# A mixture-of-experts gather: slot numbers in bfloat16 for one comparison, products ordered by token tile, and a split of the first expert's input in two steps

## What was changed

The change makes a bfloat16 copy of the slot indices, less 257 so that each is a whole number from -256 to 255, and `one_part` becomes bfloat16; its comparison adds 257 back from a one-column tile and compares with the token's number. The gather's products are issued tile by tile, with a wait for each tile's one-hot matrix instead of for the group's. The first expert's input is split in two pieces of columns: 448 columns after the seventh group is copied, the last 64 after the eighth. The first product of `widen` waits for its half of `x_rest` instead of both.

```diff
--- before.py
+++ after.py
@@ -2931,7 +2931,7 @@
         sb = lambda name, shape, dt=F32: ctx.enter_context(nc.sbuf_tensor(name, shape, dt))
         norm_s = c.mn
         s = c.signals(nc, "m", dict(turned=0, x_high=0, x_left=0, x_rest=0, negated=0, flat=0, flat_copied=0, logits=0, logits_read=0, consts=0, step=0, cum1=0, cnt=0, cum2=0, codes=0,
-                                       one=0, spread=0, dispatched=0, gathered=0))
+                                       one=0, spread=0, dispatched=0, gathered=0, iota16=0, x_early=0))
         e = c.signals(nc, "e", dict(made=0, read=0, w0_done=0, w1_done=0, gelu=0, hidden=0, h_high=0, h_rest=0, comb=0, combined=0,
                                        narrowed=0, out_copied0=0, out_copied1=0, x_high=0, x_rest=0, w_high=0, w_rest=0, o_high=0,
                                        o_rest=0, w_loaded0=0, w_loaded1=0, w_loaded2=0, wo_loaded0=0, wo_loaded1=0, wo_loaded2=0,
@@ -2949,14 +2949,18 @@
         ones = sb("m_ones", [P, P])
         iota_i = sb("m_iota_i", [P, SLOTS], mybir.dt.int32)
         iota = sb("m_iota", [P, 2, SLOTS])
+        HALF = SLOTS // 2 + 1
+        iota16 = sb("m_iota16", [P, SLOTS], BF16)
+        half = sb("m_half", [P, 1])
         LATE = (2, 3)
+        EARLY = (GR - 1) * CAP
         chunk = lambda t, j: t[:, :, j * CH:(j + 1) * CH]
         xn = lambda j: c.routed(j)[0]
         tokens = lambda k, t: xn(t // 4)[:, k, t % 4 * P:(t % 4 + 1) * P]
         squares = lambda j: c.arena[:, (j - 2) * FT * CH:(j - 1) * FT * CH].rearrange("p (m t) -> p m t", m=FT)
         factor = lambda j: c.arena[:, 4 * FT * S + j * CH:4 * FT * S + (j + 1) * CH]
         flat = c.arena[0:EXP, FT * S:2 * FT * S]
-        one_part = c.arena[:, 3 * FT * S:3 * FT * S + 2 * SLOTS].rearrange("p (i n) -> p i n", i=2)
+        one_part = c.arena[:, 3 * FT * S:3 * FT * S + SLOTS].bitcast(BF16).rearrange("p (i n) -> p i n", i=2)
         e_out = c.arena[:, 2 * FT * S:3 * FT * S].rearrange("p (g n) -> p g n", g=GR)
         comb = c.arena[:, 3 * FT * S:4 * FT * S].rearrange("p (t n) -> p t n", t=TIL)
         back = c.arena[:, 4 * FT * S:5 * FT * S]
@@ -3032,6 +3036,7 @@
                 pool.wait_ge(*s["consts"](1))
                 pool.affine_select(out=before[:], in_=ones[:], compare_op=ALU.is_gt, fill=0.0, base=0,
                                    pattern=[[1, P]], channel_multiplier=-1)
+                pool.memset(half[:], float(HALF))
                 for i in range(EXP):
                     pool.memset(order8[:, i:i + 1], float(EXP - i))
                     pool.memset(base8[:, i:i + 1], float(CAP * i + 1))
@@ -3074,21 +3079,22 @@
                             pe.wait_ge(*e["half_read"](what[3] + 1))
                     return ring_bank(what)
 
-                def gather(g, m):
-                    n = FT * g + m
-                    if m == 0:
-                        pe.wait_ge(*s["x_rest"](g + 1))
-                        pe.wait_ge(*s["one"](2 * g + 2))
-                    if n == 0:
+                def gather(g):
+                    pe.wait_ge(*s["x_rest"](g + 1))
+                    if g == 0:
                         pe.wait_ge(*s["codes"](2))
                         pe.wait_ge(*s["x_rest"](TIL // 2))
-                    if n >= WAYS:
-                        pe.wait_ge(*s["gathered"](n - WAYS + 1))
                     for t in range(2):
-                        for of in (tok_high, tok_rest):
-                            mm = pe.matmul(c.bank(n % WAYS), of[:, 2 * g + t, m * P:(m + 1) * P], one_hot[:, g % 2, t, :],
-                                           start=(t == 0 and of is tok_high), stop=(t == 1 and of is tok_rest))
-                    mm.then_inc(s["dispatched"].sem)
+                        pe.wait_ge(*s["one"](2 * g + t + 1))
+                        for m in range(FT):
+                            n = FT * g + m
+                            if t == 0 and n >= WAYS:
+                                pe.wait_ge(*s["gathered"](n - WAYS + 1))
+                            for of in (tok_high, tok_rest):
+                                mm = pe.matmul(c.bank(n % WAYS), of[:, 2 * g + t, m * P:(m + 1) * P], one_hot[:, g % 2, t, :],
+                                               start=(t == 0 and of is tok_high), stop=(t == 1 and of is tok_rest))
+                            if t == 1:
+                                mm.then_inc(s["dispatched"].sem)
 
                 def flat_logits(j):
                     pe.wait_ge(*norm_s["out"](j + 1))
@@ -3128,7 +3134,7 @@
 
                 def widen(n):
                     ex, h = divmod(n, HT)
-                    if h == 0:
+                    if h == 0 and ex:
                         pe.wait_ge(*e["x_rest"](FT * (ex + 1)))
                     pe.wait_ge(*e["w_rest"](n + 1))
                     for w, base, free, done in ((0, 0, e["gelu"], e["w0_done"]), (1, 2, e["hidden"], e["w1_done"])):
@@ -3136,6 +3142,8 @@
                             pe.wait_ge(*free(n - 1))
                         high, rest = (t[:, n % W_RING, w, :, 0:H_N(h)] for t in (w_high, w_rest))
                         for k in range(FT):
+                            if n == 0 and w == 0:
+                                pe.wait_ge(*e["x_rest"](k + 1))
                             for i, (of, x_of) in enumerate(((high, x_high), (high, x_rest), (rest, x_high))):
                                 mm = pe.matmul(c.bank(base + n % 2)[0:H_N(h), :], of[:, k, :], x_of[ex % 2][:, k, :],
                                                start=(k == 0 and i == 0), stop=(k == FT - 1 and i == 2))
@@ -3222,8 +3230,7 @@
                 leave_rest(6)
                 leave_rest(7)
                 for g in range(GR):
-                    for m in range(FT):
-                        gather(g, m)
+                    gather(g)
                 pe.wait_ge(*s["gathered"](GR * FT))
                 for n in range(UNITS):
                     widen(n)
@@ -3264,6 +3271,16 @@
                         act.wait_ge(*e["w1_done"](HT * (ex - 1)))
                     for m in range(FT):
                         act.activation(x_high[ex % 2][:, m, :], x_slots[m][:, ex, :], ACT.Copy).then_inc(e["x_high"].sem)
+
+                def split_x_early():
+
+                    act.wait_ge(*s["gathered"](FT * (GR - 1)))
+                    for m in range(FT):
+                        act.activation(x_high[0][:, m, 0:EARLY], x_slots[m][:, 0, 0:EARLY], ACT.Copy).then_inc(s["x_early"].sem)
+
+                def split_x_last(m):
+                    act.wait_ge(*s["gathered"](FT * (GR - 1) + m + 1))
+                    act.activation(x_high[0][:, m, EARLY:CH], x_slots[m][:, 0, EARLY:CH], ACT.Copy).then_inc(e["x_high"].sem)
 
                 def copy_out(ex):
                     act.wait_ge(*e["narrowed"](HT * (ex + 1)))
@@ -3324,8 +3341,10 @@
                         act.activation(to[:, :, 0, g * CAP:(g + 1) * CAP], of[:, :, 0, :], ACT.Copy)
                         swap = g ^ 1
                         act.activation(to[:, :, 1, swap * CAP:(swap + 1) * CAP], of[:, :, 1, :], ACT.Copy).then_inc(s["gathered"].sem)
-                act.wait_ge(*s["gathered"](GR * FT))
-                split_x(0)
+                        if g == GR - 1:
+                            split_x_last(m)
+                    if g == GR - 2:
+                        split_x_early()
                 for n in range(O_AHEAD):
                     split_o(n)
                 for n in range(UNITS):
@@ -3377,6 +3396,8 @@
                     for k in range(FT):
                         ins = dve.tensor_tensor(xn(j)[:, k, :], xn(j)[:, k, :], factor(j), ALU.mult)
                     ins.then_inc(norm_s["out"].sem)
+                dve.wait_ge(*s["consts"](2))
+                dve.tensor_scalar(iota16[:], iota[:, 0, :], float(-HALF), None, ALU.add).then_inc(s["iota16"].sem)
                 dve.wait_ge(*s["logits"](NCK))
                 dve.tensor_copy(logits[:].rearrange("p t e -> p (t e)"), c.bank(4)[:, 0:NP_]).then_inc(s["logits_read"].sem)
                 dve.wait_ge(*s["logits_read"](1))
@@ -3417,6 +3438,7 @@
                 dve.wait_ge(*s["cnt"](2))
                 keep(tab["m2"], tab["p2"], 1, col16["code2"])
                 dve.wait_ge(*s["codes"](2))
+                dve.wait_ge(*s["iota16"](1))
 
                 code = lambda i, t: col16[f"code{i}"][:, t:t + 1]
                 gate = lambda i, t: col16[f"g{i}"][:, t:t + 1]
@@ -3425,7 +3447,7 @@
                         dve.wait_ge(*s["dispatched"](FT * (t // 2 - 1)))
                     if t >= 2:
                         dve.wait_ge(*s["one"](t - 1))
-                    dve.tensor_scalar(one_part[:, t % 2, :], iota[:, 0, :], code(1, t), None, ALU.is_equal).then_inc(s["spread"].sem)
+                    dve.tensor_scalar(one_part[:, t % 2, :], iota16[:], half[:, 0:1], code(1, t), ALU.add, ALU.is_equal).then_inc(s["spread"].sem)
                     dve.wait_ge(*s["spread"](t + 1))
```

(14 more changed lines are left out.)

## The computation

```python
# one decoder-like block in front; its last part is a top-2 mixture of experts
x = x + _L1_ffn_ref(_layernorm(x, axis=-1), L1_ffn_router_w, L1_ffn_w0_kernel, L1_ffn_w1_kernel, L1_ffn_wo_kernel)

# inside _L1_ffn_ref: B, L, M = (4, 512, 256); G, E = (8, 8); H = 1368
x = inputs.reshape(G, S, Mm)                       # S = 256 tokens in each of 8 groups
logits = jnp.einsum('GSM,ME->GSE', x, router_w)
C = (cap + 3) // 4 * 4                             # 64 slots of each expert in each group
dispatch, combine = _gating_top2(logits, C)
expert_inputs = jnp.einsum('GSEC,GSM->EGCM', dispatch, x)
layer_w0 = jnp.einsum('EGCM,EMH->EGCH', expert_inputs, w0_kernel)
layer_w1 = jnp.einsum('EGCM,EMH->EGCH', expert_inputs, w1_kernel)
hidden = jax.nn.gelu(layer_w0, approximate=True) * layer_w1
expert_outputs = jnp.einsum('EGCH,EHM->EGCM', hidden, wo_kernel)
out = jnp.einsum('EGCM,GSEC->GSM', expert_outputs, combine)
```

## Baseline

| what | value |
|---|---|
| time, median of 3 runs | 1536.29 us (1535.77 to 1537.03) |
| the profiled execution | 1545.4 us, span 1543.6 us |
| TensorE matmul busy, whole span | 1452.9 us (94%) |
| VectorE, ScalarE, GpSimd busy | 986.8, 753.1, 494.0 us |
| VectorE, one tile of the gather | 1.18 us (starts at 1108.36, 1109.55, 1110.73) |
| last `tok_rest` copy ends, first gather product starts | 1110.48, 1110.92 us |
| gather products, start to start within a group | 0.23 us, 8 in a group |
| first products of `widen`, start to start | 0.43 us from 1132.77 to 1138.42 (13 of them), 0.23 us after |
| TensorE busy from 1133 to 1200 us | 67.00 of 67 us |

### One profiled run, no edit

One profiled execution on the slowest core, in us unless ns is written; L12 is line 12 of the kernel. 1 busy time (PEld: TensorE's weight loads), 2 busy tenths in 40 slices (PEclk: granted clock), 3 DMA queues, 4 the chain that ended last, 5 costly groups with the idle time before them and its releaser, 6 DMA issues. The chain is left out here.

```text
span 1543.6 us, 19029 instructions
## 1 busy us (share of the span) xinstructions
PE 1452.9 (94%) x6910; PEld 848.3 (55%) x6914; DVE 986.8 (64%) x1506; ACT 753.1 (49%) x1237; POOL 494.0 (32%) x410
## 2 busy tenths in 40 slices
PE   6999999989999999888999998898889999999998
PEld 3757764432232265453444443322568888888886
DVE  5774243768877743548888783676677575664853
ACT  5466344443334451543666565434655545445442
POOL 0046420123132410343111112102136655655562
PEclk9999997999999999998999999899999999999999
DMA  7000000000000000083535300000313223223201
GB/s 293 1 0 0 1 1 4 0 1 1 0 1 1 1 0 0 1 164 42 125 51 74 42 3 1 4 1 4 133 42 110 69 83 100 78 74 104 73 10 55
DMA packets 39044, 67.55 MB, mean 44 GB/s; under 512 B 3944, under 2 KB 19368, under 8 KB 38568
## 3 DMA queue, kind: packets, MB, share of 16 engines
q1 hardware_dynamic: 38952, 66.33, 16.1%
HBM read 57.80 MB, written 8.39 MB: 43 GB/s over the span
## 5 line engine op out<-in xcount | busy, mean ns | idle before, releaser
L2255 ACT ACTIVATE arena<-psum 128x512 f32<-128x512 f32 (+1 forms) x304 | 155.2, 583 | 109.9 <-PE psum L2100 109.2
L2303 DVE TENSOR_REDUCE b_mx<-psum 128x1 f32<-128x512 f32 (+3 forms) x304 | 179.6, 650 | 45.0 <-PE psum L2078 36.9
L3047 POOL TENSOR_TENSOR m_w_rest<-m_w,m_w_high 128x512 fp32r<-128x512 f32 (+1 forms) x88 | 111.6, 1270 | 155.6 <-ACT m_w_high L3246 155.6
L3497 DVE TENSOR_TENSOR m_hidden<-m_gelu,psum 128x512 f32<-128x512 f32 (+1 forms) x88 | 60.4, 686 | 148.6 <-ACT m_gelu L3338 124.4
L3140 PE MATMUL psum<-m_x_high,m_w_high 128*128 128x512 f32 (+1 forms) x352 | 138.4, 393 | 3.2 <-issue 3.2
L3053 POOL TENSOR_TENSOR m_h_rest<-m_hidden,m_h_high 128x512 fp32r<-128x512 f32 (+1 forms) x88 | 122.4, 1390 | 58.9 <-ACT m_h_high L3260 58.9
L3140 PE MATMUL psum<-m_x_rest,m_w_high 128*128 128x512 f32 (+1 forms) x352 | 138.0, 392 | 0.0
L3140 PE MATMUL psum<-m_x_high,m_w_rest 128*128 128x512 f32 (+1 forms) x352 | 138.0, 392 | 0.0
L3338 ACT ACTIVATE m_gelu<-psum 128x512 f32<-128x512 f32 (+1 forms) x88 | 52.5, 596 | 120.7 <-PE psum L3140 120.6
L1998 POOL TENSOR_SCALAR_AFFINE_SELECT arena<-arena 128x512 f32<-128x512 f32 x64 | 40.1, 637 | 212.7 <-ACT arena L2255 212.7
L1359 ACT ACTIVATE x_probs<-psum 128x1024 f32<-128x1024 f32 x56 | 57.3, 1024 | 90.9 <-PE psum L1097 90.9
(11 more groups left out here) (591 smaller groups left out, 3238.6 us busy)
## 6 DMA issues: line engine op xcount, KB each, us to landing
m_w<-w SPq DMA_DIRECT2D x32, 512.0 KB, 4.6
m_wo<-wo SPq DMA_DIRECT2D x16, 512.0 KB, 4.0
weights_sb<-weights SPq DMA_DIRECT2D x2, 2820.0 KB, 12.2
m_w<-w SPq DMA_DIRECT2D x16, 344.0 KB, 4.7
b_q_stack<-b_q_dram SPq DMA_DIRECT2D x36, 128.0 KB, 5.9
b_k_stack<-b_k_dram SPq DMA_DIRECT2D x36, 128.0 KB, 6.0
weights_sb<-weights SPq DMA_DIRECT2D x1, 3328.0 KB, 14.0
b_q_dram<-b_q_parts SPq DMA_DIRECT2D x6, 512.0 KB, 3.4
```

Source lines behind the costliest of these rows:

```text
L2255: act.activation(quad_of(g)[:, heads[0]:heads[-1] + 1, 0:n], score(i)[:, 0:len(heads) * n].rearrange("p (h n) -> p h n", n=n), ACT.Exp, sc ...
L2303: dve.tensor_reduce(mx[:, part, qi, heads[0]:heads[0] + nh], tile(("piece", p))[:, 0:nh * keys].rearrange("p (h n) -> p h n", n=keys), AX, ...
L3047: pool.tensor_tensor(w_rest[:, n % W_RING, :, :, 0:H_N(n % HT)], raw_of(n), w_high[:, n % W_RING, :, :, 0:H_N(n % HT)].bitcast(F32), ALU.s ...
L3497: dve.tensor_tensor(hidden[rows, n % 2, :], gelu[rows, n % 2, :], c.bank(2 + n % 2)[rows, :], ALU.mult)\
```

## Timing with the edit

Run time stayed within half a per cent, down by 0.3%.

The kernel takes 1531.51 us (median of 7 runs, 1528.80 to 1533.53); the kernel before, on the same chip, takes 1535.58 us (7 runs, 1533.63 to 1537.03). The ratio is 0.997, with a 95% interval of 0.9958 to 0.9983: faster by 0.17% to 0.42%, or 2.6 to 6.5 us.

The account below looks back on a forecast made before the run. The prediction took VectorE to set the gather's pace, with TensorE busy without a gap afterwards. Gather 3.3, turn 1.3 and clock 2.6 us summed to 7.2 us saved; it forecast 1529.3 us, range 1527.5 to 1533.0.

Parts of the forecast that it names:

- What bounds the stretch: In the gather, VectorE sets the pace: 1.18 us a tile against TensorE's 0.93 us for four products, so TensorE waits.
- The gather term: Gather: bfloat16 comparison 0.25 to 0.35 us instead of 0.48, tile about 1.0 us, last product earlier; 3.3 us saved.
- The order of products: End of the gather: issuing products by tile leaves four behind the sixteenth matrix instead of eight; part of the 3.3 us.
- The turn: Last gather product to first of widen: 448 columns rounded earlier cut 3.6 us to about 2.3; 1.3 us saved.
- The clock: First 13 products of widen: shorter gap keeps granted clock up, 0.23 us each instead of 0.43; 2.6 us, 3 in 4.
- The slower way: Gather comparison with two scalars costs 1.36 us, as beside GpSimd: 14 us added, near 1548 us; slower by over 0.2%: 0.02.

## Looking back

### Why the prediction was right, and which term was off

The main cause of the gain is the turn from the gather to the first expert. By rounding 448 of the 512 slot columns before the last group, the change cut TensorE's pause from 3.59 to 1.87 us, and TensorE's granted clock then stayed at 1.00 (2.4 GHz). Before, it fell to 0.50 (1.2 GHz) about 1131.5 us, within the pause, and the first 13 products of the experts took 5.65 us instead of 3.04. Pause and clock together are 1.72 + 2.61 = 4.33 us of the 6.37 us that the changed stretch became shorter. The other 2.04 us come from the gather, by tiles of 1.116 instead of 1.184 us and by four products fewer behind the last matrix. With the input split in two steps but the old gather the stretch was 4.32 us shorter, clock at 1.00; with the new gather but the undivided split the pause was 3.33 us and the clock fell to 0.50. The Trainium skill, "TensorE: Matmul & The Clock Gate", section "Why this matters for your kernels", advises against idle gaps between bursts of matmuls because the clock then goes back to half rate; the trace agrees, at 0.50.

**What bounds the stretch: right.** The prediction held that VectorE paces the gather at 1.18 us a tile against 0.93 us of products. With the new order but the float32 comparison it still took 1.185 us a tile, and the gather followed each change of that number.

**The gather term, 3.3 us forecast: this is the step that was mis-sized.** It measured 2.04 us. The estimate gave the bfloat16 comparison 0.25 to 0.35 us and a tile about 1.0 us. The comparison took 0.41 us and the tile 1.116 us; the 0.116 us too much in each of the 15 steps from the first tile to the last make 1.7 us, which more than fills the missing 1.3 us. What was overlooked is the second scalar column that the new form reads. The rows of the kernel before had the price: 0.75 us for the two-source instruction with a scalar column and a second operation, 0.69 us for the plain one of the same shape. The second operation is free where it stands without a column (0.293 us with it and without it, on 128 columns), so the column costs the 0.06 us. With the second column and its addition taken away the comparison took 0.348 us. The Trainium skill, "VectorE: DVE Perf Modes", section "The perf-mode tier table (the rule you actually need)", has `tensor_scalar` between SBUF operands at twice the plain rate in float32 and at four times in bfloat16. As an estimate from that page's 0.96 GHz and one element a cycle at the plain rate, 512 columns then save 0.13 us; the traces show 0.48 and 0.348 us with one column each, so they agree with that. The bfloat16 form saves 0.13 us, and the second column gave half of it back.

**The order of products: right in kind.** It was seen as four products fewer behind the last matrix; it is worth 0.91 us, and four products of 0.23 us are 0.92.

**The turn, 1.3 us forecast:** 1.72 us measured, a little more. The subtractions took 0.62 us twice and then 0.22 us, as reckoned, but overlapped in part: 1118.18 - 1117.64 is 0.54 us, not 0.62. Two such overlaps make 0.16 of the 0.4 us; for the rest the forecast of 2.3 us names no piece that could be compared.

**The clock, 2.6 us at 3 in 4:** 2.61 us. It rested on one row, a pause of 1.8 us at 1076 us that left the clock alone. The same trace had a row against it: after 2.06 us without a product, at 541 us, the clock fell. The forecast pause of 2.3 us, about 1.9 us without a product, lay between the two, and it came out shorter than both, at 1.48 us. So the mechanism and the size were right, and the forecast that the clock would stay was a guess between two rows, which the shorter pause made come out. The size is not fixed, though: with the new gather but the undivided split the fall came only after the products had begun again, and cost 1.6 us.

**The slower way, a comparison with two scalars that took 1.36 us beside GpSimd: rightly given little.** GpSimd was idle through the gather and all 16 comparisons took 0.41 us. The 1.36 us were of an instruction on 128 columns, which took 0.34 us when GpSimd was idle.

**The sum.** 7.2 us were forecast, 6.37 us lie in the stretch, and 4.1 us between the medians (1535.58 and 1531.51), in an interval of 2.6 to 6.5 us. The forecast of 1529.3 us missed by 2.2 us, within its range of 1527.5 to 1533.0. It started from 1536.29 us, the median of three runs, and took off 7.0 us (the sum of 7.2 gives 1529.1). Measured were 4.1 us, from a kernel before that took 1535.58 us over seven runs: 2.9 us less gain, 0.7 us less to start from. Of the 2.9 us, 0.6 lie in the stretch (7.0 - 6.4) and 2.3 between the stretch and the medians. Part of that is scatter: in six executions the last layer's first matmul started between 1067.9 and 1077.8 us, though the layers in front are the same. But in every kernel with several runs the whole time gained less than the stretch: 4.1 against 6.4 us here, 1.5 against 3.3 with the new gather alone, 3.5 against 4.3 with the new split alone, and 4.9 against 7.2 with a scalar column less, where the interval ends at 6.5 us. Each stretch is of one execution, and the fall of the clock need not cost 2.6 us in every execution of the kernel before; whether that is the reason is not shown.

### What to carry to other kernels

When TensorE hands over from one stage to another, count its pause and ask what the clock does afterwards: here 1.7 us less pause gave back another 2.6 us, which no busy share shows. One pause that left the clock alone does not clear the next of its length; look at all pauses of the trace, and at more than one execution. Split off all of the hand-over work but the last piece while the engine still runs. Where a narrow type is to speed up an instruction of half a microsecond, count its scalar columns as well, and fold constants into the column that is read anyway. And where layers in front scatter by 10 us, measure a change of 6 us between two marks inside the trace, then check that the rest behind them is as long as before.

### What the runs showed of the hardware

- A column of per-partition scalars costs VectorE about 0.06 us in an instruction on 512 columns: 0.75 against 0.69 us in float32, 0.408 against 0.348 us in bfloat16. In both pairs the second has one operation less as well, but on 128 columns an instruction without a column took 0.293 us with two operations and with one.
- The clock need not fall within the pause that brings it down. With pauses of similar length (3.59 and 3.33 us) it fell 2.3 us after the last gather product started in one execution (1131.5 - 1129.18), and 4.4 us after it in the other (1125.0 - 1120.59), when products had been running again for 1 us.
- The length of a pause alone does not decide whether the clock falls. In the layers in front, which are the same in all six kernels, TensorE stands without a product for 2.06 us at one place: the clock fell there in five of the six executions. At another, of 1.74 us, it fell in one of six; after two of about 1.8 us it fell in none, and after 3.40 and 4.05 us in all six. Where pauses of up to 0.57 us stood in front of it, 1.22 us was enough in all six. The 1.48 us of the changed turn left it at 1.00 four times out of four. The windows at the pause of 2.06 us, in the kernel before and in the whole change with the float32 comparison; the first two rows are of the kernel before, the last two of the other. The engines' busy times are almost the same, the clock is not:

```profile
540.00:541.00 1.00, 0.00 (x0) 0.00 (x0) 0.90 (x2) 0.98 (x2) 0.00 (x0) 1.00 0.00 0
541.00:542.00 1.00, 0.37 (x2) 0.32 (x4) 0.53 (x1) 0.99 (x2) 0.00 (x0) 0.51 0.00 0
...
533.00:534.00 1.00, 0.00 (x0) 0.00 (x0) 0.90 (x2) 0.98 (x2) 0.00 (x0) 1.00 0.00 0
534.00:535.00 1.00, 0.39 (x2) 0.23 (x4) 0.51 (x1) 0.99 (x2) 0.00 (x0) 1.00 0.00 0
```

- The instruction that makes the bfloat16 indices took three times as long as the comparison of the same shape, 1.50 us against 0.48, while GpSimd subtracted beside it. The timeline of after:

```profile
1079.90 2.98 POOL L3052 TENSOR_TENSOR m_w_rest<-m_w,m_w_high 128x512 fp32r<-128x512 f32 x2 [9.16 <-ACT m_w_high L3253]
1080.25 1.50 DVE L3400 TENSOR_SCALAR m_iota<-m_iota 128x512 bf16<-128x512 f32 x1
```

It cost nothing, since VectorE waited for the logits until 1085.08 us. The Trainium skill, "GPSIMD Engine Reference", section "Specifications", lists GpSimd's SBUF interfaces as shared with VectorE, contended by VectorE instructions in a two-port mode, among others; the 1.50 us agree with that, and no run here tests it.
